# Token-major output projection and one joined program for feed-forward, transformer blocks, routing and experts

**Profile.** The page is one execution under the profiler, slowest core; times in us unless marked ns, Lnnn a source line. Parts: engine busy times, 40 slices in busy tenths (PEclk is TensorE's granted clock), DMA queues, the critical chain, the costliest instruction groups (busy, mean ns, idle before and its releaser), DMA issues. The chain is left out here.

```text
span 1284.0 us, 19315 instructions
## 1 busy us (share of the span) xinstructions
PE 1189.2 (93%) x5225; PEld 721.5 (56%) x5225; DVE 992.8 (77%) x3345; ACT 829.9 (65%) x1342; POOL 693.0 (54%) x848
## 2 busy tenths in 40 slices
PE   6999979958999999999999999999999997669967
PEld 5888854423545545545555455554554554548867
DVE  6999955546888888888888888888888877866446
ACT  2444432247788887887878878888788775535335
POOL 4887840224555545455555454554545576657775
PEclk9999989969999999999999999999999999679669
DMA  2000000040000200200200200200200020326553
GB/s 92 2 1 2 2 26 1 0 156 1 1 1 3 89 1 1 91 0 1 91 1 1 91 1 1 91 1 1 96 1 1 1 72 12 59 72 200 165 179 94
DMA packets 41881, 54.52 MB, mean 42 GB/s; under 512 B 13573, under 2 KB 31463, under 8 KB 41776
## 3 DMA queue, kind: packets, MB, share of 16 engines
q1 hardware_dynamic: 34608, 41.49, 10.3%
q0 software_dynamic: 7168, 11.81, 3.2%
HBM read 39.37 MB, written 24.66 MB: 50 GB/s over the span
## 5 line engine op out<-in xcount | busy, mean ns | idle before, releaser
L754 PE MATMUL bank<-xt,wf 128*128 128x512 f32 x512 | 241.0, 593 | 1.5 <-ACT c_second L957 1.5
L957 ACT ACTIVATE c_second<-bank,wf 128x512 f32<-128x512 f32 x256 | 175.5, 687 | 96.0 <-PE bank L754 82.6
L829 PE MATMUL bank<-c_second,wf 128*128 128x512 f32 x512 | 230.2, 592 | 0.0
L453 DVE TENSOR_SCALAR c_third<-bank,c_ln_mv,c_ln_rstd 128x128 f32<-128x128 f32 x512 | 174.6, 403 | 18.4 <-POOL c_ln_rstd L446 15.3
L433 DVE BATCH_NORM_STATS2 c_ln_st<-bank 128x6 f32<-128x128 f32 x512 | 113.9, 285 | 74.6 <-PE bank L426 74.6
L829 PEld LDWEIGHTS bank<-c_second,wf 128*128 128x128 f32 x512 | 97.0, 190 | 120.5 <-issue 120.5
L754 PEld LDWEIGHTS bank<-xt,wf 128*128 128x128 f32 x512 | 92.1, 190 | 94.0 <-issue 93.2
L446 POOL TENSOR_TENSOR c_ln_rstd<-c_ln_var,mhalf 128x4 f32<-128x4 f32 x128 | 132.3, 1033 | 10.0
L1379 POOL TENSOR_TENSOR c_first<-c_first 128x512 f32<-128x512 f32 x64 | 81.0, 1265 | 101.6 <-ACT c_first L989 101.6
L1396 POOL TENSOR_TENSOR c_third<-c_third,xt 128x512 f32<-128x512 f32 x64 | 81.9, 1280 | 75.5 <-ACT c_third L1011 75.5
L1404 POOL TENSOR_TENSOR c_third<-c_third,xt 128x512 f32<-128x512 f32 x64 | 81.5, 1273 | 64.5 <-ACT c_third L1032 64.5
(11 more groups left out here) (223 smaller groups left out, 2523.9 us busy)
## 6 DMA issues: line engine op xcount, KB each, us to landing
contrib<-zeros SPq DMA_DIRECT2D x32, 512.0 KB, 5.0
c_first<-in_wgu SPq DMA_DIRECT2D x32, 192.0 KB
c_first<-in_wd SPq DMA_DIRECT2D x32, 96.0 KB
wf<-in_w SPq DMA_DIRECT2D x8, 258.0 KB, 2.9
wf<-in_w SPq DMA_DIRECT2D x8, 256.5 KB, 3.0
xt<-in_xt SPq DMA_DIRECT2D x8, 256.0 KB, 5.1
rows<-base SPq DMA_DIRECT2D x8, 256.0 KB, 4.9
out<-c_third SPq DMA_DIRECT2D x32, 64.0 KB, 1.8
```

The costliest lines, as they stand in the source:

```text
L453: ts = dve.tensor_scalar(L.xn[:, c % L.ring, j, :], L.fwd[:, j * D:(j + 1) * D], L.mv[:, j, 0:1], L.rstd[:, c % 2, j:j + 1], ALU.subtract, ...
L754: pe.matmul(b_h[j % 2][:], k.wf1[:, g % 2, j * P:(j + 1) * P], k.xt[:, at(c)], start=True, stop=True).then_inc(hp_done, 1)
L829: mm = pe.matmul(b_g[:], k.wf2[:, g % 2, j * D:(j + 1) * D], h[:, c % 2, j, :], start=j == 0, stop=j == NF - 1)
L957: act.activation(h[:, c % 2, j, :], b_h[j % 2][:], ACT.Gelu_apprx_tanh, bias=k.wf1[:, g % 2, FF + j:FF + j + 1]).then_inc(hg_done, 1)
```

**Starting point.**

| | before |
|---|---|
| time, median of 3 runs | 1287.22 us (1282.85 to 1287.76) |
| the profiled execution: time, span | 1287.02 us, 1284.0 us |
| PE / DVE / ACT / POOL busy | 1189.2 / 992.8 / 829.9 / 693.0 us (93 / 77 / 65 / 54%) |
| mean granted PE clock | 0.955 of full speed |
| forward transposes of both block norms (L426) | 512, 79.7 us busy |

**Reference program.**

```python
x = _layernorm(x + _L0_attn_ref(x, ...))
x = _layernorm(x + _L0_ffn_ref(x, ...))     # (silu(x Wg) * (x Wu)) Wd, hidden 384
x = _layernorm(x + _L1_attn_ref(x, ...))    # the blocks below
x = _layernorm(x + _L1_ffn_ref(x, ...))     # experts
...
for i in range(8):
    residual = x
    Q = elu(x @ Wq[i] + bq[i]) + 1
    K = elu(x @ Wk[i] + bk[i]) + 1
    value = x @ Wv[i] + bv[i]
    KV = einsum('nsh,nsh->nh', K, value)
    Ksum = sum(K, axis=1)
    Z = 1.0 / (Q * Ksum[:, None, :] + 1e-6)
    V = Q * KV[:, None, :] * Z
    x = _ln(gelu(V @ Wo[i] + bo[i]) + residual, ln1_s[i], ln1_b[i])
    residual = x
    h = gelu(x @ W1[i] + b1[i])
    x = _ln(gelu(h @ W2[i] + b2[i]) + residual, ln2_s[i], ln2_b[i])
```

**Patch.** The feed-forward moves into the program of the blocks: the step counter starts at -4, feed-forward chunks run in steps -4 to 3 (their norm up to step 7), and in steps 0 to 3 they share the engines with the first block items. In the blocks the output projection is computed with tokens on partitions (four products of 128 tokens with qz as the stationary operand), its bias is added by DVE from a copy spread over partitions (`out_bias`), and GELU runs in place on SBUF (`out_gelu`). The first norm reads the sum from SBUF and has no forward transposes. The residual of the projection is the previous norm's output kept with tokens on partitions (`kept`), to which POOL applies scale and shift in two passes (`A_RES`), for all but the last block. Some semaphores are merged.

```diff
+    def tile(self, c, j):
+        cols = slice(j * D, (j + 1) * D)
+        return self.y[:, c % 2, cols] if self.token_major else self.bank[:, cols]
...
 def norm_stats(dve, k, L, n, c):
-    dve.wait_ge(L.fwd_done, n + 1)
+    dve.wait_ge(L.y_ready if L.token_major else L.fwd_done, n + 1)
     for j in range(TPC):
-        st = dve.bn_stats(L.st[:, j, :], L.fwd[:, j * D:(j + 1) * D])
-    st.then_inc(L.stat_done, 1)
-    dve.wait_ge(L.stat_done, n + 1)
...
-def stage_b(nc, k, a):
...
+        kept = k.base[:].rearrange("p (c j) d -> p c j d", j=TPC)
+        chunks = lambda x: x.rearrange("p (j d) -> p j d", d=D)
+        k.by_column = third[:, 6 * CH:6 * CH + 2 * 3 * D].rearrange("p (r w) -> p r w", r=2)
+        column = lambda g, i: k.by_column[:, g % 2, i * D:(i + 1) * D].unsqueeze(1).to_broadcast([P, TPC, D])
+        L1 = Norm(nc, ctx, sem, "c_ln1", None, b_back, k.eps6, quad(part(third, 2, 2)), 2, pair(part(third, 0, 2)), token_major=True)
+        L2 = Norm(nc, ctx, sem, "c_ln2", b_fwd, b_back, k.eps6, kept, NC, pair(part(third, 4, 2)))
+        zb_done, res_done = sem("zb_done"), sem("res_done")
+
+        A_WO, A_N1, A_W1, A_W2, A_N2, A_RES = 1, 2, 3, 4, 5, 6
+        HEAD = 4
...
+            def out_product(s):
+                if i := item(s, A_WO):
+                    n, g, c = i
+                    pe.wait_ge(wokv_done, n + 1)
+                    pe.wait_ge(qz_done, n + 1)
+                    done(pe, g2_done, s, A_W2 if chunk(s, 0) is None else A_W2 + 1)
+                    if (c_ := chunk(s, 1)) is not None:
+                        pe.wait_ge(B.y_ready, c_ + 1)
+                    for j in range(TPC):
+                        mm = pe.matmul(b_g[:, j * D:(j + 1) * D], qz[:, c % 2, j * TILE:(j + 1) * TILE], wo_kv[:, c % 2, :], start=True, stop=True)
+                    mm.then_inc(wo_done, 1)
+
...
-                if i := item(s, A_N1):
-                    n, g, c = i
-                    done(pe, L2.xn_done, s, A_N2 + 1)
-                    norm_fwd(pe, k, L1, n, c)
...
-                if i := item(s, A_WO):
-                    n, g, c = i
-                    pe.wait_ge(wokv_done, n + 1)
-                    pe.wait_ge(qz_done, n + 1)
-                    done(pe, g2_done, s, A_W2)
-                    pe.matmul(b_g[:], wo_kv[:, c % 2, :], qz[:, c % 2, :], start=True, stop=True).then_inc(wo_done, 1)
+                if chunk(s, 0) is None:
+                    out_product(s)
                 w1_half(s, 2)
...
+            def out_gelu(s):
+                if i := item(s, A_WO):
+                    n, g, c = i
+                    act.wait_ge(zb_done, n + 1)
+                    act.activation(g1[:], g1[:], ACT.Gelu_apprx_tanh).then_inc(g1_done, 1)
...
                 gelu_half(s, 0)
-                if i := item(s, A_WO):
-                    n, g, c = i
-                    if c == 0:
-                        weights(act, g)
-                    act.wait_ge(wo_done, n + 1)
-                    done(act, L1.y_ready, s, A_WO + 1)
-                    act.activation(g1[:], b_g[:], ACT.Gelu_apprx_tanh, bias=k.wo[:, g % 2, D:D + 1]).then_inc(g1_done, 1)
+                if chunk(s, 0) is None:
+                    out_gelu(s)
                 gelu_half(s, 2)
...
+            def out_bias(s):
+                if i := item(s, A_WO):
+                    n, g, c = i
+                    dve.wait_ge(wo_done, n + 1)
+                    done(dve, L1.y_ready, s, A_WO + 1)
+                    dve.tensor_tensor(chunks(g1), chunks(b_g[:]), column(g, 0), ALU.add).then_inc(zb_done, 1)
+
...
                     dve.wait_ge(v_done, n + 1)
                     dve.scalar_tensor_tensor(kv[:], b_v[:], k.wqkv[:, g % 2, 3 * D + 2:3 * D + 3], kf[:], ALU.add, ALU.mult,
                                              accum_out=kvsum[:, c:c + 1]).then_inc(kv_done, 1)
+                if not mixed:
+                    out_bias(s)
...
+                if (i := item(s, A_RES)) and i[1] < BLOCKS - 1:
+                    n, g, c = i
+                    if c == 0:
+                        weights(pool, g)
+                    pool.wait_ge(L2.back_done, n + 1)
+                    pool.tensor_tensor(kept[:, c, :, :], kept[:, c, :, :], column(g, 1), ALU.mult).then_inc(res_done, 1)
+                    pool.wait_ge(res_done, 2 * n + 1)
+                    pool.tensor_tensor(kept[:, c, :, :], kept[:, c, :, :], column(g, 2), ALU.add).then_inc(res_done, 1)
...
                 if i := item(s, A_WO):
                     n, g, c = i
                     pool.wait_ge(g1_done, n + 1)
-                    done(pool, L1.fwd_done, s, A_WO + 2)
-                    pool.tensor_tensor(L1.y[:, c % 2, :], g1[:], k.xt[:, at(c)], ALU.add).then_inc(L1.y_ready, 1)
+                    done(pool, L1.xn_done, s, A_WO + 2)
+                    if n < NC:
+                        pool.wait_ge(B.xn_done, n + 1)
+                    else:
+                        pool.wait_ge(res_done, 2 * (n - NC) + 2)
+                    pool.tensor_tensor(chunks(L1.y[:, c % 2, :]), chunks(g1), kept[:, c, :, :], ALU.add).then_inc(L1.y_ready, 1)
...
-        stage_b(nc, k, a)
-        stage_cd(nc, k, a)
+        stage_bcd(nc, k, a)
```

More of the change, by code:

```diff
@@ L35 @@
 W1COLS = 3 * D + 3
-O_LN1 = D + 1
+O_LN1 = D
 O_F1 = O_LN1 + 2
@@ L401, with __init__ @@
 class Norm:
-    def __init__(self, nc, ctx, sem, name, fwd_bank, back_bank, eps, xn=None, ring=2, y=None):
+    def __init__(self, nc, ctx, sem, name, bank, back_bank, eps, xn, ring, y, token_major=False):
         sb = lambda n, s: ctx.enter_context(nc.sbuf_tensor(f"{name}_{n}", s, F32))
-        self.fwd, self.back, self.eps, self.ring = fwd_bank, back_bank, eps, ring
-        self.mark, self.y = sb("mark", [P, 1]), sb("y", [P, 2, CH]) if y is None else y
+        self.bank, self.back, self.eps, self.ring, self.token_major = bank, back_bank, eps, ring, token_major
+        self.mark, self.y, self.xn = sb("mark", [P, 1]), y, xn
         self.st, self.mv = sb("st", [P, TPC, 6]), sb("mv", [P, TPC, 2])
         self.var, self.rstd = sb("var", [P, TPC]), sb("rstd", [P, 2, TPC])
[L410 to L413, removed]
+        self.y_ready, self.mv_done, self.rstd_done, self.xn_done, self.back_done = (
+            sem(f"{name[2:]}_{n}") for n in ("y_ready", "mv_done", "rstd_done", "xn_done", "back_done"))
+        self.fwd_done = None if token_major else sem(f"{name[2:]}_fwd_done")
+    def tile(self, c, j):
+        cols = slice(j * D, (j + 1) * D)
+        return self.y[:, c % 2, cols] if self.token_major else self.bank[:, cols]
 def wait_older(eng, sem, n, ago):
@@ L438, in norm_stats @@
         ag = dve.bn_aggr(L.mv[:, j, :], L.st[:, j, :])
-    ag.then_inc(L.aggr_done, 1)
+    ag.then_inc(L.mv_done, 1)
 def norm_rstd(pool, k, L, n, c):
-    pool.wait_ge(L.aggr_done, n + 1)
-    pool.tensor_tensor(L.var[:], L.mv[:, :, 1], L.eps[:], ALU.add).then_inc(L.var_done, 1)
-    pool.wait_ge(L.var_done, n + 1)
+    pool.wait_ge(L.mv_done, 2 * n + 2)
+    pool.tensor_tensor(L.var[:], L.mv[:, :, 1], L.eps[:], ALU.add).then_inc(L.rstd_done, 1)
+    pool.wait_ge(L.rstd_done, 2 * n + 1)
     pool.tensor_tensor(L.rstd[:, c % 2, :], L.var[:], k.mhalf[:], ALU.pow).then_inc(L.rstd_done, 1)
 def norm_apply(dve, k, L, n, c):
-    dve.wait_ge(L.rstd_done, n + 1)
+    dve.wait_ge(L.rstd_done, 2 * n + 2)
     wait_older(dve, L.back_done, n, L.ring)
     for j in range(TPC):
-        ts = dve.tensor_scalar(L.xn[:, c % L.ring, j, :], L.fwd[:, j * D:(j + 1) * D], L.mv[:, j, 0:1],
+        ts = dve.tensor_scalar(L.xn[:, c % L.ring, j, :], L.tile(c, j), L.mv[:, j, 0:1],
                                L.rstd[:, c % 2, j:j + 1], ALU.subtract, ALU.mult)
@@ L655, in stage_cd @@
         mask = side[:].bitcast(BF16)[:, :, :, 2 * E:3 * E]
+        fw = side[:].rearrange("p c j w -> p (c j w)")[:, 0:3 * HIDDEN]
+        fh = fourth[:].rearrange("p (r j w) -> p r j w", r=2, j=NJ)
+        fs = pair(part(sixth, 0, 2))
+        B = Norm(nc, ctx, sem, "c_ffn", b_fwd, b_back, k.eps5, kept, NC, pair(part(fifth, 0, 2)))
+        (fw_done, proj_done, fsilu_done, fh_done, down_done, ffn_ready, copied) = map(
+            sem, "fw_done proj_done fsilu_done fh_done down_done ffn_ready copied".split())
         got_mask = got.bitcast(BF16)[:, :, 2 * (D + E):2 * (D + E) + E]
@@ L711, in _ @@
                 if g >= 2:
-                    sp.wait_ge(x_ready, NC * g)
+                    sp.wait_ge(x_ready, NC * (g - 1))
+                    sp.wait_ge(res_done, 2 * NC * (g - 1))
                 load_block(sp, k, a, g)
@@ L744, in _, with gate_up @@
         def _(pe):
+            def gate_up(c, j):
+                m = NJ * c + j
+                if m >= 1:
+                    pe.wait_ge(fsilu_done, m)
+                pe.matmul(b_h[0][:], fw[:, j * P:(j + 1) * P], k.xt[:, at(c)], start=True, stop=True).then_inc(proj_done, 1)
+                if m >= 1:
+                    pe.wait_ge(fh_done, m)
```

(171 more changed lines are left out.)

116 lines of the change are left out of this document (66 added, 50 removed).

**Estimate beforehand.** The prediction took a ring of waits through in-order queues, about 16.0 us a step, to replace TensorE (12.26 us an item) as the bound: 1287 + 209 + 10 - 20 = 1486, given as 1485 us, range 1405 to 1535.

**After the run.** Change in run time: +14.5%.

The changed kernel takes 1472.82 us (median of 4 runs, 1472.09 to 1474.58); the kernel before took 1286.43 (4 runs), and the ratio is 1.1451, 95% interval 1.1435 to 1.1467: slower by 14.5%, or 186 us. The spans of the two profiles differ by about as much: 1471.3 - 1284.0 = 187.3 us.

What follows compares the result with a forecast made beforehand.

Steps and rivals of the forecast that it cites:

- The sum of the ring: In the blocks, a new ring through in-order queues, once per step: parts sum to 15.74, with hand-overs about 16.0 us.
- ScalarE, projection's GELU to z: On ScalarE: this GELU 0.63, two hidden GELUs 1.26, then eviction, table load and exponentials to z 4.71; 6.60 us.
- GpSimd, qz and two passes: On GpSimd: qz and, ahead of the residual add, two new residual passes, each like its 1.27 us add; 3.81 us.
- residual add to the second norm's apply: From the start of GpSimd's residual add to the second norm's apply: 2.56 us.
- apply to the bias add: On VectorE, from the second norm's apply to the end of the K-V product: 2.03 us.
- hand-overs beside these: Waits between engines, which take the forecast sum from 15.74 to about 16.0 us a step.
- 56 steps (those with residual passes): In the blocks, the residual passes run for 56 items, each 3.74 us longer: +209 us.
- 20 us from joining the stages: Between feed-forward and blocks, drain and refill (17 us idle, clock of 0.94 in the first 190 us) should shrink by about 20 us.
- the steps without residual passes: The other eight items in the blocks, at about 13.5 us, add 10 us.
- TensorE's saving: In the blocks, four forward transposes fewer per item on TensorE, counted as 22 us, but off the path.
- the 40 us that were named as the most: Upper limit for the dropped forward transposes on TensorE: half of the 79.7 us of that row.
- The opposite case of the prediction: Queues slip, the ring does not close within one step, TensorE stays the bound: 22 + 20 us saved, 1245 us; faster 0.13.

**Why the prediction was right.**

**The direction and the mechanism held.** Forecast were 1485 us (1405 to 1535), measured 1472.82 against 1286.43 for the kernel before. The cause of the loss is a ring of waits through engines that each take their work in program order. VectorE adds the projection's bias as the last act of its step; ScalarE's GELU waits for that, and in ScalarE's queue the exponentials of the next step, which give z, stand behind this GELU; GpSimd multiplies Q by z (qz) and, ahead of the second norm's residual add, does two residual passes; VectorE's second norm waits for that add and the reciprocal root, and the bias add stands behind it. One turn takes 15.63 us, against 12.27 us that a step took when TensorE set the pace, and hardly any time in the ring is idle. With the bias add moved ahead of the second norm's apply and the residual passes behind its reciprocal root, and every instruction kept, the kernel took 1282.36 us, 0.9979 times the kernel before (0.9966 to 0.9991): the order is the whole loss, not the work.

**The sum of the ring was 0.4 us too long.** The prediction put it together from durations of the kernel before, part by part; measured in the trace of the changed kernel:

| part of the ring | forecast us | measured us |
|---|---|---|
| ScalarE, projection's GELU to z | 6.60 | 6.39 |
| GpSimd, qz and two passes | 3.81 | 3.93 |
| residual add to the second norm's apply | 2.56 | 2.57 |
| apply to the bias add | 2.03 | 1.95 |
| bias add | 0.74 | 0.71 |
| hand-overs beside these | 0.26 | 0.08 |
| sum | 16.0 | 15.63 |

The largest miss is on ScalarE: operations on the same engine overlap by about 0.1 us (starts at 602.90 and 603.43, the first 0.63 us long), so durations added up are too long and distances between starts are right. The hand-overs, for which 0.26 us were allowed, took 0.08. GpSimd's part was longer than forecast, since qz took 1.40 us and not 1.27. Forecast were 56 steps (those with residual passes) at +3.74, 209 us; 56 x 3.36 (15.63 - 12.27) makes 188.

**The price of either link.** With the bias add alone moved ahead of the second norm's apply, the step was 13.48 us and the kernel 1351.35; with the residual passes alone moved behind the reciprocal root, 13.70 us and 1363.89. Neither alone brings back 12.27, since behind each stands another ring: in the first case from ScalarE's eviction of the second norm's output over z, qz, the passes, the apply and the back transposes to the next eviction, 13.47 us; in the second the ring through the bias add again, which then goes from z over ScalarE's next table load and GELU to the residual add. In both cases what was saved is the shortening of the step times about 56 (2.15 x 56 = 120 of 121 us; 1.93 x 56 = 108 of 109 us).

**The step that failed: 20 us from joining the stages.** The prediction counted on the drain between feed-forward and blocks. Measured up to the first item of the second block, the changed kernel gains 1.4 us. Two steps of the ring lie in that stretch already (6.7 us), so the joining itself gave about 8 us; with bias add and passes both moved this item starts 9.9 us earlier than before the change, and the next one 4.9. The windows view from 186 to 360 us of the kernel before, and then of the kernel after:

```profile
186.00:360.00 174.00, 153.37 (x432) 72.21 (x432) 107.37 (x364) 88.54 (x120) 53.16 (x67) 0.92 0.10 34
```

```profile
186.00:360.00 174.00, 151.60 (x450) 72.61 (x450) 109.80 (x370) 91.91 (x124) 59.98 (x72) 0.95 0.10 36
```

TensorE idles 20.6 us before and 22.4 us after, at granted clocks of 0.92 and 0.95. Block items do start earlier (the first at 220.2 us, not 269.2), but of the steps that follow the third to the sixth take 17 to 21 us each. The ring does not make them so long, as they take 17 to 22 us with both moves too. From 264 to 305 us TensorE is busy 34 of 41 us; what else holds these steps was not tried.

That the sum came within 13 us is partly luck. Forecast was 209 for the ring, 10 for the steps without residual passes and -20 for the joining, 199 in all; measured in the spans, 188 for the ring, -8 up to item 8, 2 in the long first step behind it and 5 from the last step on, 187 in all. The ring taken too long by 21 us and the gain of 12 that did not come offset each other in part.

**TensorE's saving was about as forecast and came to nothing.** Forecast were 22 us over 64 items, 0.35 us each, from dropping four transposes; how 22 follows from the 40 us that were named as the most, the prediction does not say. With both moves TensorE needs 11.84 us of a 12.27 us step, 0.42 less than before; but it then waits those 0.43 us for the second norm's apply. The 3 us by which that kernel is faster than the kernel before (1282.36 against 1285.39 in 13 runs beside it) lie outside the steady steps. The opposite case of the prediction, that the ring would not close and 42 us would be saved, did not come about: 55 of the 56 steps took 15.61 to 15.66 us, and the other 18.37.

**Busy shares do not name the cause.** TensorE, at 83% the busiest engine of the changed kernel, only follows: its wait of 2.5 us a step ends with VectorE's apply, a link of the ring among engines that are 55 to 65% busy. Of VectorE's work, 65% of the span, the ring holds apply, K-V product and bias add, 2.66 of 15.63 us. The Trainium skill, Perfetto Trace Analysis, section Identifying the Most-Contended Engine, advises to optimize first the engine with the highest occupancy, with TensorE's headroom judged by its share of peak work or its weight loads (51% busy here) and not by its busy matmuls. The runs do not bear that out here: the time came back with two changes of order and no engine's work reduced. The Trainium skill's section Optimization Strategy on the same page, to find the gaps and the semaphore that ends them, is what leads around the ring here.

**What to carry to other kernels.**

Before an operation is moved to another engine in a pipelined step, walk the program order from it: if its result releases an engine whose next work, over any number of engines, must pass before the operation can come round again, the sum of that walk is the shortest step, however idle the engines are. A step of constant length in which no engine is full was the sign of such a ring here, and the list of waits named its links. New work is best put behind what the ring needs in its engine's queue; with nothing removed, two such moves were worth 190 us of 1473 here.

**What the runs showed of the hardware that was not expected.**

Four VectorE operations of 128x128 f32 from SBUF to SBUF took 1.11 us together in the changed kernel and 5.20 us when they started together with a run of four GpSimd operations of 1.26 us each, one VectorE operation, 1.30 to 1.43 us long, for each of GpSimd's. That was in the run in which only the projection's GELU was moved behind the hidden GELUs (1614.55 us). Another pair of operations shows that either engine can be the one that is lengthened: before the change a VectorE operation of 128x512 that started 0.10 us behind qz took 1.45 us and qz 1.27; after it, the same operation started 0.15 us ahead of qz and took 0.42, and qz 1.40. Operations that read PSUM did not suffer: with the residual passes moved behind the reciprocal root, the second norm's four applies started at 607.37 us beside a GpSimd pass that ran from 607.31 to 608.57, and took 1.37 us, as ever. The Trainium skill, SBUF — State Buffer, section SBUF: two separate sides, says that VectorE, in a two-port mode or with two inputs in SBUF, and GpSimd share a port pair, which the one that starts first holds for a whole instruction; the 5.20 us agree with a whole instruction's hold, but not with the first to start: the first of the four VectorE operations started 0.08 us ahead of GpSimd's and still took 1.43 us. In which mode the four ran, no run here shows. Moving a norm's input from PSUM to SBUF thus made its time depend on the phase of another engine.

TensorE's granted clock between 450 and 830 us fell from 1.00 to 0.94 in the changed kernel, in which TensorE waits 2 to 3 us in each step. The Q products of two successive steps there:

```profile
602.21 1.55 PE L729 MATMUL bank<-xt,wqkv 128*128 128x512 f32 x2
...
617.84 1.02 PE L729 MATMUL bank<-xt,wqkv 128*128 128x512 f32 x2
```

The first came after a wait of 2.96 us, with a granted clock of 0.61 from 602.0 to 606.4 us (a mix of the two levels, 1.2 and 2.4 GHz), and the two K passes behind it took 1.92 us; the second came after a wait of 2.10 us, at 1.00 (2.4 GHz), and its K passes took 1.02 us. Both steps lasted 15.63 us, since TensorE was not in the ring: the lower clock is not the cause of the loss.
